# A graph layer with four column chunks at once, and expert rows gathered and combined inside it

## What was changed

- Both graph layers use the order of pieces that layer 1 had: four chunks at once, and then three.
- Layer 2 no longer finds the expert rows added and the statistics made. For each of the 13 pairs of row tiles, in the first chunk's turn, VectorE combines four gathered rows, makes the statistics, and later the inverse roots; the gathers are issued by GpSimd from the layer's own block, four ahead at most. The two blocks between the mixture and layer 2 are gone.
- Scaling a row tile (before on VectorE, with the mean subtracted) is now a ScalarE activation with a bias and a scale, in both layers.
- Layer 1 loads x in four groups (2, 8, 8 and 8 tiles); the parameters and the last two groups are issued after the first rows are scaled. The statistics of x are made pair by pair.
- The query and key bias is added by one VectorE operation over 128x512, after which the next product may overwrite the PSUM bank; the rounding is one ScalarE copy from SBUF and the low part one VectorE subtract, where there were four of each reading PSUM. The tail's positions are closer together.
- TensorE waits for the row of ones of attention only ahead of the first scores, not ahead of the first maxima.

```diff
-def piece_order(first):
-    together = 4 if first else 0
+def piece_order():
+    jobs = [(c, pc) for pc in range(PIECES) for c in range(TOGETHER)]
+    jobs += [(c, pc) for c in range(TOGETHER, CHUNKS) for pc in range(PIECES)]
     ends = [jobs.index((c, PIECES - 1)) for c in range(CHUNKS)]
-        turns, banks = ends, [c & 1 for c in range(CHUNKS)]
+    turns = [ends[TOGETHER - 1] + 6 * c for c in range(CHUNKS - 1)] + ends[-1:]
+    banks = [c if c < TOGETHER else c - TOGETHER & 1 for c in range(CHUNKS)]
...
         turned_at = at_positions([(at + 12 + 3 * q, p) for at, c, p, q in pairs])
-        copied_at = at_positions([(at + 17 + 4 * q, p) for at, c, p, q in pairs])
-        produced_at = at_positions([(at + 14 + 4 * q + 2 * i, 2 * p + i) for at, c, p, q in pairs for i in range(2)])
-        taken_at = at_positions([(at + 19 + 4 * q + 2 * i, 2 * p + i) for at, c, p, q in pairs for i in range(2)])
+        copied_at = at_positions([(at + 16 + 3 * q, p) for at, c, p, q in pairs])
+        produced_at = at_positions([(at + 13 + 3 * q + i, 2 * p + i) for at, c, p, q in pairs for i in range(2)])
+        taken_at = at_positions([(at + 17 + 3 * q + i, 2 * p + i) for at, c, p, q in pairs for i in range(2)])
+        split_at = at_positions([(at + 18 + 3 * q + i, 2 * p + i) for at, c, p, q in pairs for i in range(2)])
...
# GpSimd, layer 2
+            for n in range(TOP_K * NT):
+                if n >= GOT:
+                    pool.wait_ge(added, n - GOT + 1)
+                pool.indirect_dma_start(out=got[:, n % GOT, :], out_offset=None, in_=m.results0,
+                                        in_offset=bass.IndirectOffsetOnAxis(m.gets[n % TOP_K][:, n // TOP_K:n // TOP_K + 1], 0))\
+                    .then_inc(come[n % GOT], 16)
             keep(0)
...
# ScalarE
+            def scale_rows(pc):
+                act.wait_ge(offset_made, pc + 1)
+                for k in (2 * pc, 2 * pc + 1):
+                    if k >= 2 * PIECE:
+                        act.wait_ge(y_lo_made, k - 2 * PIECE + 1)
+                    act.activation(y[:, k % (2 * PIECE), :], m.x[:, k, :], ACT.Identity, bias=offset[:, k:k + 1],
+                                   scale=factor[:, k:k + 1]).then_inc(t_made, 1)
...
-            def take_product(k):
-                act.wait_ge(produced, k + 1)
+            def round_product(k):
+                act.wait_ge(lifted, k + 1)
                 if k >= 2:
                     act.wait_ge(qk_kept[k % 2], k // 2 * 32)
-                for g in range(G):
-                    last = act.activation(qk_hi[:, k % 2, g, :], ps_qk[:, g * P:(g + 1) * P], ACT.Identity, bias=m.cols[:, 4 + g:5 + g])
-                last.then_inc(read, 1)
+                act.activation(qk_hi[:, k % 2].rearrange("p g n -> p (g n)"),
+                               qk_lo[:, k % 2].bitcast(F32).rearrange("p g n -> p (g n)"), ACT.Copy).then_inc(read, 1)
...
             if first:
-                for h in range(2):
-                    act.dma_start(m.x[:, h * HALF:(h + 1) * HALF, :], t["x"][:, h * HALF:(h + 1) * HALF, :]).then_inc(x_loaded[h], 16)
+                load_x(0)
+                load_x(1)
+                sum_rows(0)
+            root_rows(0)
+            scale_rows(0)
+            if first:
                 for dst, src in ((m.wg0, t["W0"]), (m.wg1, t["W1"]), (m.gate, t["gate"]), (m.router, t["router"]),
                                  (m.rows, t["rows"]), (m.cols, t["cols"]), (m.bias8, t["bias8"])):
                     act.dma_start(dst[:], src).then_inc(params_loaded, 16)
...
+                load_x(2)
+                load_x(3)
...
# TensorE
                 if k:
-                    pe.wait_ge(split, k)
+                    pe.wait_ge(lifted, k)
...
# VectorE
+            def combine(pc):
+                for n in range(4 * pc, 4 * pc + 4):
+                    k, which = n // TOP_K, n % TOP_K
+                    dve.wait_ge(come[n % GOT], 16 * (n // GOT) + 16)
+                    if which:
+                        dve.wait_ge(added, n)
+                    dve.scalar_tensor_tensor(m.x[:, k, :], got[:, n % GOT, :], m.weights[which][:, k:k + 1], m.x[:, k, :],
+                                             ALU.mult, ALU.add).then_inc(added, 1)
+                dve.wait_ge(added, 4 * pc + 4)
+
+            def see_rows(pc):
+                at = slice(2 * pc, 2 * pc + 2)
...
+                else:
+                    combine(pc)
+                for k in (2 * pc, 2 * pc + 1):
+                    counts.inc(dve.bn_stats(m.st[:, k, :], m.x[:, k, :]))
...
+            def invert_rows(pc):
...
+                inverse_root(dve, counts, seen_rooted, pc + 1, m.roots[:, both, at], m.guarded[:, both, at], m.root_tmp[:, both, at])
...
-                for g in range(G):
-                    last = dve.scalar_tensor_tensor(qk_lo[:, k % 2, g, :], ps_qk[:, g * P:(g + 1) * P], m.cols[:, 4 + g:5 + g],
-                                                    qk_hi[:, k % 2, g, :].bitcast(F32), ALU.add, ALU.subtract)
-                last.then_inc(split, 1)
+                dve.tensor_tensor(qk_lo[:, k % 2].bitcast(F32), ps_qk.rearrange("p (g n) -> p g n", n=P),
+                                  m.cols[:, 4:4 + G].rearrange("p (g a) -> p g a", a=1).broadcast_to([P, G, P]), ALU.add).then_inc(lifted, 1)
+
+            def split_product(k):
+                dve.wait_ge(read, k + 1)
+                dve.tensor_tensor(qk_lo[:, k % 2], qk_lo[:, k % 2].bitcast(F32), qk_hi[:, k % 2].bitcast(F32), ALU.subtract).then_inc(split, 1)
...
                     split_piece(g)
-                    if first and pc + 1 < PIECES:
+                    if pc + 1 < PIECES:
                         if c == 0:
-                            guard_degrees(pc + 1)
+                            see_rows(pc + 1)
                         elif c == 2:
-                            invert_degrees(pc + 1)
-                            for k in (2 * pc + 2, 2 * pc + 3):
-                                scale_row_tile(k)
+                            invert_rows(pc + 1)
                         elif c == 3:
                             for k in (2 * pc + 2, 2 * pc + 3):
                                 split_row_tile(k)
...
# the mixture; the first one is now called with x=None
+        if x is not None:
+            mixture_gather(nc, m, s, results, m.gets[:n_rows], m.weights, x)
...
# attention, TensorE
-            pe.wait_ge(ones_row, 1)
             for cycle in sorted(jobs):
                 g, c = divmod(cycle, CYCLES)
+                if cycle == 0:
+                    pe.wait_ge(ones_row, 1)
...
# between the first mixture and layer 2
-            row_stats(nc, m, s)
             graph_layer(nc, m, t, s, False)
```

More of the change, by code:

```diff
@@ L96, in make_constants @@
     c.settle(pool)
[L99 to L123, removed]
 def inverse_root(dve, c, rooted, n, r, w, tmp):
@@ L230 @@
 RAW_RING = {True: 5, False: 4}
+TOGETHER = 4
+X_GROUPS = [(0, 2), (2, 10), (10, 18), (18, NT)]
+GOT = 4
 WIDTHS = [min(RCHUNK, NP - c * RCHUNK) for c in range(-(-NP // RCHUNK))]
@@ L266, in graph_layer @@
 def graph_layer(nc, m, t, s, first):
-    jobs, ends, turns, banks = piece_order(first)
+    jobs, ends, turns, banks = piece_order()
     w, dis, bias = (m.wg0, m.dis0, m.rows[:, 0, :]) if first else (m.wg1, m.dis1, m.rows[:, 1, :])
-    raw_ring, together = RAW_RING[first], 4 if first else 1
+    raw_ring = RAW_RING[first]
     pairs = [(turns[c], c, k // 2, q) for c in range(CHUNKS) for q, k in enumerate(chunk_tiles(c)[::2])]
@@ L301, in graph_layer @@
     if first:
-        made, params_loaded, x_loaded = s("made"), s("params_loaded"), [s("x_loaded0"), s("x_loaded1")]
+        made, params_loaded, x_loaded = s("made"), s("params_loaded"), [s(f"x_loaded{n}") for n in range(len(X_GROUPS))]
         rows_loaded, summed, reduced = [s("rows_loaded0"), s("rows_loaded1")], s("rows_summed"), s("rows_reduced")
-        x_rooted, guard, deg_rooted = s("x_var_rooted"), s("degree_guarded"), s("degree_rooted")
+        clamped, clamp_rooted = s("degree_clamped"), s("clamped_rooted")
         zero_made, cleared = s("zero_made"), s("slots_cleared")
@@ L308, in graph_layer @@
         wide_loaded, normed2, biased = s("qkv_loaded"), s("tiles_normed2"), s("bias_added")
+        come, added = [s(f"row_come{n}") for n in range(GOT)], s("row_added")
+        lifted = s("qk_lifted")
         x_kept, qk_kept, split = s("x_kept"), [s("qk_kept0"), s("qk_kept1")], s("qk_split")
-        m.pool_dma.extend([x_kept] + qk_kept)
+        m.pool_dma.extend([x_kept] + qk_kept + come)
     with ExitStack() as ctx:
@@ L315, in graph_layer @@
         y_hi, y_lo = sb("y_hi", [P, NT, D], F32R), sb("y_lo", [P, NT, D], F32R)
-        factor = sb("y_factor", [P, NT])
+        factor, offset = sb("y_factor", [P, NT]), sb("y_offset", [P, NT])
         raw = sb("adj_raw", [P, raw_ring, PIECE * RCHUNK])
         hi, lo = sb("adj_hi", [P, PIECE_RING, PIECE * RCHUNK], F32R), sb("adj_lo", [P, PIECE_RING, PIECE * RCHUNK], F32R)
```

(146 more changed lines are left out.)

47 lines of the change are left out of this document (13 added, 34 removed).

## What the kernel has to compute

```python
x = x + _L0_gnn_ref(_layernorm(x), adj, W, b)       # graph layer 1
x = x + _L0_ffn_ref(_layernorm(x)[None], ...)[0]    # mixture of 8 experts, top 2
x = x + _L1_gnn_ref(_layernorm(x), adj, W, b)       # graph layer 2, with relu
x = x + _L1_ffn_ref(_layernorm(x)[None], ...)[0]    # attention, then a second mixture
...
# a graph layer
dis = (adj.sum(axis=1) + EPS) ** (-0.5)
h = (dis[:, None] * adj * dis[None, :]) @ x
return h @ W.T + b
...
# the first mixture, last step: two expert rows per token, weighted
combined = jnp.einsum('ted,te->td', expert_out, gate_output)
```

## Baseline

| what | value |
|---|---|
| time, median of 3 | 3026.3 us (3022.4 to 3031.05) |
| profiled execution, its own time | 3025.53 us |
| its span | 3023.5 us |
| TensorE busy | 2478.0 us (82%) |
| VectorE busy | 1986.7 us (66%) |
| ScalarE busy | 1560.6 us (52%) |
| GpSimd busy | 1239.5 us (41%) |
| DMA | 375.96 MB, mean 124 GB/s |

### One profiled run, no edit

The page is one execution under the profiler, slowest core; times in us unless marked ns, Lnnn a source line. Parts: engine busy times, 40 slices in busy tenths (PEclk is TensorE's granted clock), DMA queues, the critical chain, the costliest instruction groups (busy, mean ns, idle before and its releaser), DMA issues. The chain is left out here.

```text
span 3023.5 us, 54950 instructions
## 1 busy us (share of the span) xinstructions
PE 2478.0 (82%) x20856; PEld 1917.0 (63%) x20856; DVE 1986.7 (66%) x2976; ACT 1560.6 (52%) x2667; POOL 1239.5 (41%) x738
## 2 busy tenths in 40 slices
PE   4999607999951998975999999999999998308993
PEld 3778507999951877762666666666666665308992
DVE  6775506888855655535777777777777772337883
ACT  3554306777721444431666666666666666206771
POOL 0010060000033011112888888888888888230003
PEclk9999858999975999985999999999999999558996
DMA  9987026666633545426000000030000000116663
GB/s 374 406 332 285 29 90 230 233 239 235 235 108 125 188 140 180 144 80 153 10 14 15 16 9 15 16 78 14 15 15 10 14 14 1 45 51 238 230 244 103
DMA packets 118479, 375.96 MB, mean 124 GB/s; under 512 B 22224, under 2 KB 56400, under 8 KB 100496
## 3 DMA queue, kind: packets, MB, share of 16 engines
q1 hardware_dynamic: 96192, 302.78, 28.0%
q0 software_dynamic: 20800, 65.82, 6.5%
q10 hardware_dynamic: 1296, 4.75, 0.4%
HBM read 314.30 MB, written 58.98 MB: 123 GB/s over the span
## 5 line engine op out<-in xcount | busy, mean ns | idle before, releaser
L1273 POOL TENSOR_TENSOR at_pool_sum<-at_pool_sum,at_probs 128x1024 f32<-128x1024 f32 x364 | 866.5, 2380 | 96.3 <-ACT at_probs L1398 55.2
L1427 DVE TENSOR_REDUCE at_part_max<-ps_x 128x2 f32<-128x1024 f32 x624 | 734.5, 1221 | 231.0 <-PE ps_x L1329 230.7
L1398 ACT ACTIVATE at_probs<-ps_s 128x512 f32<-128x512 f32 x1352 | 698.3, 603 | 322.4 <-PE ps_s L1288 289.1
L1288 PE MATMUL ps_s<-at_qst,at_kst 97*128 97x256 f32 x2704 | 517.6, 311 | 4.8 <-ACT at_probs L1398 4.0
L1288 PEld LDWEIGHTS ps_s<-at_qst,at_kst 97*128 97x128 f32 x2704 | 368.8, 189 | 217.9 <-ACT at_probs L1398 122.8
L583 PE MATMUL ps_acc<-adj_hi,y_hi 128*128 128x512 f32 (+1 forms) x728 | 291.7, 401 | 154.8 <-DVE adj_lo L628 140.4
L1305 PE MATMUL ps_oz<-at_probs,k_xhat 128*32 128x256 f32 (+1 forms) x5408 | 391.4, 386 | 0.0
L628 DVE TENSOR_TENSOR adj_lo<-adj_raw,adj_hi 128x1024 fp32r<-128x1024 f32 (+1 forms) x182 | 213.2, 1172 | 252.1 <-ACT adj_hi L423 250.9
L423 ACT ACTIVATE adj_hi<-adj_raw 128x1024 fp32r<-128x1024 f32 (+1 forms) x182 | 178.5, 994 | 249.9 <-PE ps_acc L585 244.3
L1055 POOL DMA_DIRECT2D results<-ex_res x54 | 39.5, 731 | 642.5 <-DVE ex_res L1042 642.5
L585 PE MATMUL ps_acc<-adj_hi,y_lo 128*128 128x512 f32 (+1 forms) x728 | 281.0, 386 | 0.0
(11 more groups left out here) (200 smaller groups left out, 4004.0 us busy)
## 6 DMA issues: line engine op xcount, KB each, us to landing
ex_w<-w SPq DMA_DIRECT2D x108, 1024.0 KB, 6.8
adj_raw<-adjT SPq DMA_DIRECT2D x156, 512.0 KB, 4.4
k_xhat<-adj SPq DMA_DIRECT2D x26, 1664.0 KB, 8.5
slots<-zeros POOLq DMA_DIRECT2D x27, 512.0 KB, 24.3
ex_rows<-slots SPq DMA_DIRECT2D x54, 256.0 KB, 2.8
results<-ex_res POOLq DMA_DIRECT2D x54, 256.0 KB, 2.7
at_qst<-qk_parts SPq DMA_DIRECT2D x78, 128.0 KB, 2.6
ex_b<-b SPq DMA_DIRECT2D x54, 128.0 KB, 2.1
```

The source lines that it names most:

```text
L1273: pool.tensor_tensor(pool_sum[:, g % 2], pool_sum[:, g % 2], probs[:, tile % RING], ALU.add).then_inc(pool_added, 1)
L1288: last = pe.matmul(ps_s[:, unit % S_BANKS, hh, :], kst[:, 2 * j + hh, k * P:(k + 1) * P], qst[:, g % 2, 2 * j + hh, :], start=True, stop=True)
L1398: act.activation(probs[:, tile % RING, 2 * j:2 * j + 2], ps_s[:, unit % S_BANKS], ACT.Exp, scale=scale).then_inc(taken, 1)
L1427: dve.tensor_reduce(part_max[:, g % 2, heads, qt, kc], ps_x[:, pair, :], AX.X, ALU.max).then_inc(x_free, 1)
```

## Measured

The edit saved 2.2% of the run time.

| | before | changed |
|---|---|---|
| time, median | 3028.68 us (3022.4 to 3031.33, 4 runs) | 2961.39 us (2960.15 to 2963.57, 4 runs) |
| ratio | | 0.9782 (95% interval 0.9764 to 0.9800) |
| span of the profiled execution | 3023.5 us | 2958.5 us |
| TensorE busy | 2478.0 us (82%) | 2472.5 us (84%) |
| VectorE busy | 1986.7 us | 1993.0 us |

The changed kernel is faster by 67 us, and its time is 41 us above the forecast. TensorE's busy time is nearly the same, 2472.5 against 2478.0 us, so what changed is above all its idle time. Five stretches add up to the span. Their bounds are read off the time lines: the first gather, the first and the last matmul group on adjacency pieces in layer 2, and GpSimd's memset that opens attention.

The account below looks back on a forecast made before the run. TensorE was taken to set layer 2's pace, hiding whatever runs under the pieces. Gains of 80 + 25 + 7 + 3 less 8 lost gave 107 us, so about 2920 us, with a range of 2895 to 2952 us.

Parts of the forecast that it names:

- the gain counted for the closer tails of layer 2: Layer 2: query and key products' 39.0 us wait for the low parts shrinks, one VectorE add freeing the bank; 25 us gained.
- layer 1, counted as a small gain: Layer 1: an earlier first piece meets a stage with the DMA engines full (share 1.01, 408 GB/s); 3 us gained.
- the forecast had 80: Ahead of layer 2: TensorE's 100 us idle stretch shrinks to about 20 us, taking 80 us off the path.
- The estimate of 20 us: Ahead of layer 2: four gathers, four adds, first statistics and roots, scaling and split remain, about 20 us of 100.
- The loss feared in the four-chunk half: Layer 2: VectorE's 11 us a round beside TensorE's 11 us; nearly level engines block each other, 8 us lost.
- Attention: 7 us counted: Attention's start: maxima go ahead of the memset of ones but wait for their keys; 7 of 20.7 us gained.
- The slower case of the forecast: Layer 2: gathers and VectorE's in-order chain make 13 rounds 20 us instead of 11, costing 117 us; about 3035 us.

## Looking back

### Why the prediction was wrong: the gain was there, but two losses that were not counted took 50 us of it

The forecast was faster, 2920 us in a range of 2895 to 2952 us. The kernel is faster, at 2961.39 us and outside the range. The main cause of the gain is the one that was named. Two other steps failed: the gain counted for the closer tails of layer 2 did not reach the time, and layer 1, counted as a small gain, became a loss.

**The main cause of the measured gain** is that the block of 52 gathers, and the statistics behind it, no longer stand alone in front of layer 2. The stretch from the first gather to layer 2's first piece fell from 91.9 to 17.6 us, 74.3 us, where the forecast had 80. With the gathers alone put back into a block of their own the kernel took 3022.07 us, 61 us more than the changed kernel, with 61 us more of TensorE's idle time in front of the layer. In that kernel the first piece came 78.6 us after the first gather, against 91.9 us before the change. These remaining 13 us belong to the statistics and the start of the layer, which no run separates. The estimate of 20 us for what would be left of TensorE's idle stretch was 6 us short: it is 25.7 us.

**The loss feared in the four-chunk half did not come.** The forecast charged 8 us, since it estimated 11 us of work in a round of four pieces for VectorE and for TensorE alike. TensorE was busy 145.77 of the 146 us of that half, 11.2 us a round; VectorE was busy 122.48 us, 9.4 us a round, so it had room.

**The tails: 25 us were counted, and almost nothing came.** The tail is what each finished chunk of layer 2 still goes through; the forecast counted 25 us of gain there, 17 us with the 8 us above taken off. The step said that the query and key products' wait of 39.0 us would shrink, because one VectorE add frees the PSUM bank. It did, to 6.2 us. But the products then waited 41.9 us for the transposed tile (1.1 us before), so that the layer from its first to its last piece took 357.6 us against 360.9 us. The cause stands one engine further up. ScalarE waited 38.7 us for the copy of x to memory, and behind that wait stood its transposed tiles and its roundings of the next pieces: after a wait that ended at 1143.30 us, its time line has the transposed tile at 1144.29 us and the next rounding at 1145.19 us. The copy was late since GpSimd issued it behind query and key stores and the bias of earlier chunks (in one case 14.5 us after its rows were ready), an order that did no harm while chunks ended 13 pieces apart and does harm with tails every 6. With GpSimd's issues alone put in order of readiness the kernel took 2929.47 us, and the layer 322.2 us. The order is worth 32 us, the largest part of what was missing. With it mended, the layer is 38.7 us shorter than before the change, more than twice the 17 us counted; how much of that comes from four chunks at once, from the closer positions and from the single add, no run separates. The forecast read the waits of before as a list of what there was to gain; it did not ask what the closer positions would ask of the one queue whose order was left as it was.

From issue to landing such a copy of 512 KB took 2.9 us in the median. The Trainium skill, DMA: Bandwidth & Descriptors, section Anatomy of one DMA — SWDGE (gpsimd) path, gives about 2.0 us fixed plus bytes over 436 GB/s, which makes an estimate of 3.2 us; the trace agrees nearly. So a late copy costs what stands before it in GpSimd's order, and then 2.9 us.

**Layer 1: 3 us were counted as a gain, and 14 us were lost.** The step said that an earlier first piece (32.8 instead of 39.8 us, which came) meets a stage in which the DMA engines are full. The DMA share of 1.01 was misread as the limit of the pace. TensorE and ScalarE never waited for a load in that half, before or after, and VectorE only 0.4 us, after. SyncE, which issues the loads, itself waited: of the 170 us from 45 to 215 us of before, 143 us for VectorE or ScalarE to free a buffer. And when the pace fell, the DMA share fell too, from 0.96 (45 to 215 us) to 0.88 (45 to 227 us). First SyncE's waits of before and the two windows, of before and after:

```profile
SPq L400 <- DVE adj_lo L628: 62.2, 43, 4.5
SPq L384 <- ACT k_xhat L406: 49.0, 10, 4.9
SPq L384 <- DVE k_deg L601: 32.0, 10, 3.4
...
45.00:215.00 170.00, 154.93 (x616) 120.48 (x615) 131.95 (x203) 96.51 (x114) 0.00 (x0) 0.95 0.96 379
...
45.00:227.00 182.00, 147.24 (x584) 115.99 (x583) 132.39 (x235) 102.68 (x131) 0.00 (x0) 0.93 0.88 344
```

The waits of the compute engines in these two stretches, before and then after, say who set the pace:

```profile
ACT k_dis L411 <- DVE deg_tmp L604: 45.0, 11, 4.2
DVE adj_lo L628 <- ACT adj_hi L423: 32.8, 14, 2.6
ACT y_hi L416 <- DVE gnn_sums L609: 22.3, 12, 1.9
...
PE ps_acc L583 <- ACT adj_hi L423: 14.3, 11, 1.9
```

```profile
ACT k_roots L392 <- DVE k_guarded L616: 54.8, 11, 5.4
DVE adj_lo L636 <- ACT adj_hi L410: 43.6, 16, 3.5
...
PE ps_acc L570 <- ACT adj_hi L410: 29.4, 11, 3.3
ACT gnn_sums L399 <- DVE y_offset L624: 17.8, 11, 1.6
```

ScalarE waits for VectorE, VectorE for ScalarE, and TensorE for both: a closed chain in each of 13 rounds (row sums, roundings, reduction, root, scaling). The change put more links into it, the statistics of the pair and the scaling on ScalarE, and a round went from 13.5 to 14.95 us. The four-chunk half ends at 227.2 us instead of 215.2 us. With the scaling alone back on VectorE, it ended at 219.4 us and the kernel took 2954.08 us; with all of layer 1 as before it ended at 215.1 us and the kernel took 2949.75 us. So the scaling is worth some 8 us of the half. The statistics in the rounds and the postponed loads were not separated by a run; that so little waits for a load there speaks for the statistics, but does not show it. Of the 14.0 us at the first gather, 12.0 us are there at the end of the four-chunk half. The other 2 us are within what the stretch behind it varies by: 663.5 to 668.0 us in three profiled kernels that do not differ up to there.

The Trainium skill, Perfetto Trace Analysis, section Identifying the Most-Contended Engine, says that the occupancy of the 16 DMA engines misleads and that HBM utilization, the DMA throughput against its peak, should be used instead. In this case the throughput, 408 GB/s, looked like a limit as well; it took the list of waits to tell that it was not.

**Attention: 7 us counted, 3.1 us came.** TensorE did start its first maxima 4.1 us after the memset began, when the keys had landed, and not 11.2 us after it, so the start is 7 us earlier, as forecast. The rest of the kernel after the memset was only 3.1 us shorter. This stretch took 1628.9 to 1634.5 us in the profiled runs of five further kernels that do not differ in it, so the size of what reached the end is not settled by these traces.

**The sum, in the end.** With both losses undone, and the gathers still inside, the kernel took 2910.86 us, ratio 0.9618 to the kernel before. That is 9 us below the forecast, and that it is so near is in part luck. Against the kernel before, its profiled execution gained 74.2 us up to the first piece of layer 2 (80 counted), 38.8 us in the layer (17 counted) and 7.1 us from the memset on (7 counted), while layer 1 and the first mixture cost 1.4 us (3 counted as a gain). The gain of the tails was counted far too low, and the two losses were not counted at all. The slower case of the forecast has a slip in its sum: rounds of 20 us add 117 us in place of the 8 already counted, which gives about 3029 us and not 3035.

### What to carry to other kernels

When stages are packed closer, list what each in-order queue issues, with the position at which each item becomes ready, and sort by it: a transfer that something waits for must not stand behind stores that nothing waits for. Before calling a stage bound by a busy unit, look whether any engine waits for that unit; if the waits are only between two compute engines, an instruction added between them can lengthen each round even if no engine is full, as the scaling did here by 0.6 us a round. And when a wait shrinks, look at the same instruction's other waits before counting the gain.

### What the runs showed of the hardware that was not expected

The late copies cost clock as well as time. Windows of the changed kernel around one wait, from 1130 us on: TensorE ran at full clock, idled 7.17 us up to 1145.35 us, and the stretch that holds the restart has a mean granted clock of 0.75, between the level of 1.2 GHz (0.5) and that of 2.4 GHz (1.0), and then 1.00 again.

```profile
1130.00:1142.00 12.00, 8.18 (x39) 6.48 (x37) 4.73 (x12) 1.82 (x3) 5.85 (x6) 0.99 0.52 193
1142.00:1155.00 13.00, 9.65 (x53) 8.96 (x53) 3.50 (x5) 5.62 (x9) 0.00 (x0) 0.75 0.14 45
1155.00:1170.00 15.00, 14.82 (x82) 12.59 (x82) 13.28 (x41) 6.36 (x12) 3.00 (x4) 1.00 0.34 123
```

Over the whole three-chunk half the clock was 0.91 with the late copies and 0.99 without them, so part of the 32 us is clock given back. From layer 2's first piece to its last, TensorE was busy 320.4 us with the late copies and 311.7 us without them, some 9 us less for the same products, while its idle time fell from 37.6 to 11.3 us:

```profile
909.00:1267.00 358.00, 320.42 (x1583) 271.47 (x1584) 236.57 (x574) 153.04 (x246) 94.71 (x89) 0.94 0.51 168
...
914.00:1237.00 323.00, 311.74 (x1582) 264.77 (x1583) 246.86 (x573) 153.39 (x246) 95.10 (x89) 0.98 0.54 186
```

The Trainium skill, TensorE: Matmul & The Clock Gate, section HAM oscillation — how this bites in real kernels, describes a kernel that falls back to the slow clock at each wait for a load; here it is a wait for a transposed tile, with the same effect.

GpSimd's gathers took 951 ns each in a block of their own and 1191 ns in the mean within layer 2, beside the pieces. It did not matter there: GpSimd waited 64.3 us for VectorE to free the slots, and VectorE, once the pieces ran, only 2.5 us for gathered rows.
